# The last batch of a second attention: four score banks, two mix banks, and an earlier load of the shared down weights

### Which function is being tuned?

```python
def _L1_xattn_ref(hidden_states, encoder_hidden_states, Wq, Wk, Wv, Wo, q_norm_w, k_norm_w):
    ...
    q = (hidden_states @ Wq).reshape(B, S, N_HEADS, HEAD_DIM)          # 16 heads of 128
    k = (encoder_hidden_states @ Wk).reshape(B, S_enc, N_KV_HEADS, HEAD_DIM)   # 4 heads
    v = (encoder_hidden_states @ Wv).reshape(B, S_enc, N_KV_HEADS, HEAD_DIM)
    q = rms_norm(q, q_norm_w)
    k = rms_norm(k, k_norm_w)
    k = jnp.repeat(k, groups, axis=2)
    v = jnp.repeat(v, groups, axis=2)
    scores = jnp.einsum('bqhd,bkhd->bhqk', q, k) * scale
    probs = jax.nn.softmax(scores, axis=-1)
    out = jnp.einsum('bhqk,bkhd->bqhd', probs, v)
    out = out.reshape(B, S, N_HEADS * HEAD_DIM)
    return out @ Wo
...
# x = x + tanh(g) * attention_0(layernorm(x), ctx)
# x = x + tanh(g) * ternary_ffn(layernorm(x))
# x = x + tanh(g) * attention_1(layernorm(x), ctx)      <- the stage of the change
# x = x + tanh(g) * experts(layernorm(x))               32 routed, top 6, and one shared (two halves)
```

### What was edited?

In the last batch (b = 15), the scores of groups 2 and 3 go to the two projection banks, which no projection uses any more, and TensorE makes the scores of all four groups ahead of the rest of the step. Groups 1 and 3 of the last batch transpose and mix in the feed-forward layer's bank `ps_f`, groups 0 and 2 in `ps_mix`, and the transpose of a group waits for the bank read two groups earlier. The load of the shared experts' down weights moves from the start of the expert block to batch 3 of the middle block, and its buffer lives in both. To make room, `product` is dropped: the feed-forward layer multiplies in place in `curve`, and the wait of `curve_of` is one count later.

```diff
@@ -803,7 +803,6 @@
         x_int_t = sb("x_int_t", [P, KD, P], BF16)
         curve = sb("curve", [P, 2, PIECE])
-        product = sb("product", [P, 2, PIECE])
@@ -842,6 +841,13 @@
         ps_f_bf = ps_f[:, :].bitcast(BF16)
 
+
+        def score_bank(b, g):
+            return ps_proj[g % 2] if b == NB - 1 and g >= 2 else ps_score[g % 2]
+
+        def mix_bank(b, g):
+            return ps_f if b == NB - 1 and g % 2 else ps_mix
+
@@ -904,6 +910,7 @@
                 elif b == 3:
                     sp.dma_start(keep.shared_gu[:, :, :, :], w.gu[EXPERTS:].rearrange("e (k p) n -> p e k n", p=P)).then_inc(shared_in, 16)
+                    sp.dma_start(keep.shared_down[:, :, :, :], w.down_e[EXPERTS:].rearrange("e (k p) n -> p e k n", p=FH)).then_inc(shared_in, 16)
@@ -1000,9 +1007,12 @@
                 if g == 0:
                     pe.wait_ge(turned_read, NP * (b + 1))
-                after(pe, probs_ready, GROUPS * b + g - 1)
+                if b == NB - 1 and g >= 2:
+                    pe.wait_ge(normed_ready, NP * NB)
+                else:
+                    after(pe, probs_ready, GROUPS * b + g - 1)
                 for h in range(SHARE):
-                    mm = pe.matmul(ps_score[g % 2][:, h * P:(h + 1) * P], q_t[:, b % 2, g, h * P:(h + 1) * P], k_t[:, b % 2, g, :],
+                    mm = pe.matmul(score_bank(b, g)[:, h * P:(h + 1) * P], q_t[:, b % 2, g, h * P:(h + 1) * P], k_t[:, b % 2, g, :],
@@ -1010,15 +1020,19 @@
                 pe.wait_ge(weights_ready, n + 1)
 
-                after(pe, out_read, n)
+                if b == NB - 1 and g:
+                    pe.wait_ge(out_read, n - 1)
+                    pe.wait_ge(f_done, NB)
+                else:
+                    after(pe, out_read, n)
                 for h in range(SHARE):
-                    mm = pe.transpose(ps_mix[:, h * P:(h + 1) * P], probs[:, g % 2, h, :], keep.identity[:, :])
+                    mm = pe.transpose(mix_bank(b, g)[:, h * P:(h + 1) * P], probs[:, g % 2, h, :], keep.identity[:, :])
                 mm.then_inc(w_turned, 1)
 
             def mix(b, g):
                 n = GROUPS * b + g
                 pe.wait_ge(w_t_ready, n + 1)
-                pe.matmul(ps_mix[:, :], values[:, b % 2, g * P:(g + 1) * P], weights_t[:, g % 2, :],
+                pe.matmul(mix_bank(b, g)[:, :], values[:, b % 2, g * P:(g + 1) * P], weights_t[:, g % 2, :],
@@ -1035,13 +1049,14 @@
                 quant, up, down, first, second, third, fourth = stages(i)
                 if second is not None:
-                    score(second, 0)
+                    for g in range(GROUPS if first is None else 1):
+                        score(second, g)
                 if first is not None:
                     turn_x(first)
                     project(first, 0)
                     project_v(first)
                 for g in range(GROUPS):
-                    if second is not None and g + 1 < GROUPS:
+                    if second is not None and first is not None and g + 1 < GROUPS:
@@ -1110,14 +1125,14 @@
             def multiply(b, k):
                 dve.wait_ge(curve_ready, PIECES * b + k + 1)
-                dve.scalar_tensor_tensor(product[:, k % 2, :], curve[:, k % 2, :], 1.0, ps_f[:, 0:PIECE],
+                dve.scalar_tensor_tensor(curve[:, k % 2, :], curve[:, k % 2, :], 1.0, ps_f[:, 0:PIECE],
                                          ALU.add, ALU.mult).then_inc(hidden_ready, 1)
 
             def hide(b, k):
                 if k == 0:
                     after(dve, h_int_ready, 2 * b)
                 dve.wait_ge(hidden_ready, 2 * (PIECES * b + k) + 1)
-                dve.scalar_tensor_tensor(hidden[:, k * PIECE:(k + 1) * PIECE], product[:, k % 2, :], gate_scale[:, b % 2, 0:1],
+                dve.scalar_tensor_tensor(hidden[:, k * PIECE:(k + 1) * PIECE], curve[:, k % 2, :], gate_scale[:, b % 2, 0:1],
@@ -1171,7 +1186,7 @@
                 dve.wait_ge(score_ready, n + 1)
                 after(dve, probs_ready, n - 1)
-                dve.tensor_reduce(bias[:, g % 2, :], ps_score[g % 2][:, :].rearrange("p (h m) -> p h m", h=SHARE), AX, ALU.max,
+                dve.tensor_reduce(bias[:, g % 2, :], score_bank(b, g)[:, :].rearrange("p (h m) -> p h m", h=SHARE), AX, ALU.max,
@@ -1190,7 +1205,7 @@
                 dve.wait_ge(w_turned, n + 1)
                 after(dve, out_ready, n - 1)
-                dve.tensor_copy(weights_t[:, g % 2, :], ps_mix[:, :]).then_inc(w_t_ready, 1)
+                dve.tensor_copy(weights_t[:, g % 2, :], mix_bank(b, g)[:, :]).then_inc(w_t_ready, 1)
@@ -1308,7 +1323,7 @@
                 act.wait_ge(gu_ready, PIECES * b + k + 1)
                 act.wait_ge(gates_ready, b + 1)
-                after(act, hidden_ready, 2 * (PIECES * b + k) - 3)
+                after(act, hidden_ready, 2 * (PIECES * b + k) - 2)
@@ -1339,7 +1354,7 @@
                 after(act, w_turned, n - 1)
                 for h in range(SHARE):
-                    op = act.activation(probs[:, g % 2, h, :], ps_score[g % 2][:, h * P:(h + 1) * P], ACT.Exp,
+                    op = act.activation(probs[:, g % 2, h, :], score_bank(b, g)[:, h * P:(h + 1) * P], ACT.Exp,
@@ -1376,7 +1391,7 @@
                         act.wait_ge(out_ready, n + 1)
                         after(act, merged, n - 1)
-                        act.activation(out_t[:, g % 2], ps_mix[:, :].rearrange("p (h n) -> p h n", h=SHARE), ACT.Copy).then_inc(out_read, 1)
+                        act.activation(out_t[:, g % 2], mix_bank(second, g)[:, :].rearrange("p (h n) -> p h n", h=SHARE), ACT.Copy).then_inc(out_read, 1)
@@ -1540,7 +1555,6 @@
         @block.sync
         def _(sp):
-            sp.dma_start(keep.shared_down[:, :, :, :], w.down_e[EXPERTS:].rearrange("e (k p) n -> p e k n", p=FH)).then_inc(shared_in, 16)
@@ -1572,7 +1586,7 @@
         @block.tensor
         def _(pe):
-            pe.wait_ge(shared_in, 16)
+            pe.wait_ge(shared_in, 2 * 16)
@@ -1644,8 +1658,6 @@
                     if first:
                         after(pe, y_read, y - 1)
-                    if j == 0:
-                        pe.wait_ge(shared_in, 2 * 16)
@@ -1902,11 +1914,11 @@
 
             keep.w_down = ctx.enter_context(nc.sbuf_tensor("w_down", [FH, EXPERTS, 2, D], F32, side="right"))
+            keep.shared_down = ctx.enter_context(nc.sbuf_tensor("shared_down", [FH, SHARED, 2, D], F32, side="right"))
             middle_layers(nc, keep, w, shared_in, weights_in)
         with ExitStack() as moe:
             sb = lambda n, shape, dt=F32: moe.enter_context(nc.sbuf_tensor(n, shape, dt))
             keep.w_gu = sb("w_gu", [P, EXPERTS, KE, 2 * FE])
-            keep.shared_down = sb("shared_down", [FH, SHARED, 2, D])
```

### What did one profiled run look like?

One profiled execution on the slowest core, in us unless ns is written; L12 is line 12 of the kernel. 1 busy time (PEld: TensorE's weight loads), 2 busy tenths in 40 slices (PEclk: granted clock), 3 DMA queues, 4 the chain that ended last, 5 costly groups with the idle time before them and its releaser, 6 DMA issues. The chain is left out here.

```text
span 1404.3 us, 25297 instructions
## 1 busy us (share of the span) xinstructions
PE 1241.6 (88%) x7208; PEld 793.4 (56%) x7208; DVE 827.7 (59%) x2197; ACT 639.2 (46%) x1769; POOL 625.2 (45%) x717
## 2 busy tenths in 40 slices
PE   2689989984589999999999999997999999999998
PEld 1234444431256666666656566665677777777776
DVE  6778888862356666667666666654433333433345
ACT  1156666773245554545555555543333333333332
POOL 4333434421233345545554445443315556655651
PEclk9999999996689999999999999999999999999999
DMA  8334444413997011020200000001936666666656
GB/s 300 95 97 115 111 101 104 106 35 94 352 351 244 5 48 51 28 66 29 68 22 25 25 29 28 25 24 41 343 89 105 107 105 108 106 106 105 109 90 194
DMA packets 140821, 146.91 MB, mean 105 GB/s; under 512 B 13523, under 2 KB 132915, under 8 KB 140435
## 3 DMA queue, kind: packets, MB, share of 16 engines
q1 hardware_dynamic: 116627, 114.74, 28.4%
q0 software_dynamic: 24064, 30.57, 12.9%
HBM read 68.70 MB, written 76.16 MB: 103 GB/s over the span
## 5 line engine op out<-in xcount | busy, mean ns | idle before, releaser
L1828 POOL DMA_INDIRECT token_sums<-h_results,h_rows x128 | 197.4, 1542 | 162.4 <-DVE h_results L1807 90.0
L525 ACT ACTIVATE probs<-ps_prob 128x512 f32<-128x512 f32 x256 | 148.9, 597 | 88.6 <-PE ps_prob L293 86.6
L448 DVE TENSOR_REDUCE top<-ps_score 128x2 f32<-128x512 f32 x256 | 169.2, 684 | 18.6 <-PE ps_score L293 16.4
L1660 PE MATMUL h_ps_gu<-w_gu,h_x_t 128*128 x512 | 172.9, 460 | 0.0
L1673 ACT ACTIVATE h_act_gate<-h_ps_gu 128x176 f32<-128x176 f32 x160 | 50.8, 318 | 258.9 <-PE h_ps_gu L1660 258.9
L1790 DVE TENSOR_TENSOR h_h<-h_ps_gu,h_act_gate 128x176 f32<-128x176 f32 x160 | 54.7, 342 | 157.0 <-ACT h_act_gate L1673 157.0
L1650 PE MATMUL h_ps_y<-w_down,h_h_t 88*128 x512 | 134.5, 385 | 0.0
L976 PE MATMUL g_ps_proj<-w_q,g_x_t 128*128 128x512 f32 x256 | 122.2, 600 | 9.6 <-ACT g_values L1359 9.6
L1031 PE MATMUL g_ps_x<-w_o,g_out_t 128*128 128x256 f32 x512 | 121.2, 380 | 0.7 <-ACT g_out_t L1379 0.7
L1342 ACT ACTIVATE g_probs<-g_ps_score,g_bias 128x128 f32<-128x128 f32 x256 | 90.7, 376 | 62.9 <-DVE g_bias L1174 62.9
L768 POOL DMA_INDIRECT expert_rows<-r_xn,r_send_row x96 | 99.6, 1037 | 38.8 <-issue 24.4
(11 more groups left out here) (221 smaller groups left out, 2512.4 us busy)
## 6 DMA issues: line engine op xcount, KB each, us to landing
expert_rows<-empty SPq DMA_DIRECT2D x3, 6800.0 KB, 45.7
h_rows<-expert_rows SPq DMA_DIRECT2D x128, 136.0 KB, 2.5
stack_scratch<-parts SPq DMA_DIRECT2D x192, 64.0 KB, 2.0
w_gu<-in_d_gu SPq DMA_DIRECT2D x32, 352.0 KB
q_stack<-stack_scratch SPq DMA_DIRECT2D x32, 192.0 KB, 3.3
k_stack<-stack_scratch SPq DMA_DIRECT2D x32, 192.0 KB, 4.2
expert_rows<-empty SPq DMA_DIRECT2D x1, 5848.0 KB, 24.1
w_down<-in_d_down SPq DMA_DIRECT2D x8, 704.0 KB
```

Of the source, the lines that this page charges most:

```text
L448: dve.tensor_reduce(top[:, b % 2, half, j, 2 * couple:2 * couple + 2], ps_score[j][:, :].rearrange("p (k n) -> p k n", k=2), AX, ALU.max). ...
L525: act.activation(probs[:, couple % 2, half, j], ps_prob[j][:, :].rearrange("p (k n) -> p k n", k=2), ACT.Exp, scale=float(HD0) ** -0.5).th ...
L1660: mm = pe.matmul(ps_gu[s % 2][:, 0:2 * FE].unsqueeze(1), x_t[:, (turns(s) - 1) % 2, k, :], up_weights(s, k), start=(k == 0), stop=(k == KE ...
L1828: pool.indirect_dma_start(keep.sums[n % 2][:, :], bass.IndirectOffsetOnAxis(ap=rows[:, n % ROWS_AHEAD, :].bitcast(U32)[:, ROW_TOKEN:ROW_TO ...
```

### What were the times without the change?

| | before |
|---|---|
| median of three executions | 1409.57 us |
| the profiled execution's own time | 1407.17 us |
| its span in the trace | 1404.3 us |
| TensorE busy (share of the span) | 1241.6 us (88%) |
| VectorE, ScalarE, GpSimd busy | 827.7, 639.2, 625.2 us |
| mean granted TensorE clock | 0.974 |

### What happened to the run time?

Run time stayed within half a per cent, down by 0.42%.

| | before | after |
|---|---|---|
| median | 1408.71 us (20 executions) | 1402.05 us (20 executions) |
| ratio, with its 95% interval | | 0.9958 (0.9943 to 0.9974) |
| profiled execution, its span | 1407.17 us, 1404.3 us | 1400.47 us, 1398.7 us |
| last step of the attention begins | 956.01 us | 953.70 us |
| last step, first score to last residual add | 27.47 us | 24.27 us |

A forecast was written before the change was run, and what follows sets the result against it. The prediction took the last attention step as bound by the engine-to-engine chain, not TensorE. Savings of 3.7 + 0.6 + 0.5 = 4.8 us, less 0.4 us for lower clock, gave 1405.2 us, range 1402.0 to 1409.0 us.

The forecast's parts named there:

- The step is bound by the chain between engines: Last step of second attention: TensorE busy only 5.41 of 7 us, then 10.50 of 14; savings reach the end whole.
- First wait: VectorE's maximum of group 2 waits for scores behind group 0's mix; made at once, 3.7 us saved, inherited by a transpose.
- Second wait: VectorE's maximum of group 3 in the last step waits 0.59 us for its scores; about 0.6 us saved.
- Third wait: Transpose of group 3 waits 0.78 us for its one bank's read; two banks save about 0.5 us.
- 0.4 us given back for the lower clock: Clock averaging 0.79 at 963 to 970 us may now fall on a mix or merge, costing some 0.4 us.
- The load and the multiplication in place give and cost nothing: Down weights' first use showed no wait; gate matmuls already wait for the later product, so neither changes the time.
- The way to the other side: Denser start changes TensorE's clock, rest of step at half speed: up to 10.5 us more, 1415.3 us; slower by over 0.5%: 0.05.

### Why was the prediction right, and which of its terms was off?

The main cause of the measured gain is the order of TensorE's work in the last batch of the second attention. Before, the scores of group 2 were made behind the mix of group 0. VectorE took their row maximum ahead of the division of group 1, so it stood idle for 3.68 us, and everything of group 1 waited with it. With only the scores made at once, the last step (first score to last residual add) took 25.06 us instead of 27.47 us, and the kernel's ratio was 0.9937 (0.9917 to 0.9957). With the second mix bank alone the step took 26.92 us and the ratio was 0.9999; with the load and the multiplication in place alone the ratio was 1.0007. The whole change gives a step of 24.27 us.

Point by point:

- *The step is bound by the chain between engines, and a microsecond saved in it reaches the end.* Right. The expert block behind it took 418.4 us before and 418.3 us after. Over all eight kernels that were profiled it took between 416.6 and 419.6 us, shortest where its first 4 us ran at a clock of 1.00.
- *First wait, 3.7 us, of VectorE for the scores of group 2, passed on to the transpose of group 1.* That transpose came 7.32 us after the first score instead of 11.10 us: 3.78 us, right as a sum. But not all of it was a wait for an order. 1.36 us of the 11.10 us were TensorE at the low clock: with transposes filling the idle gaps of the kernel before, and the clock at 1.00, the transpose came after 9.74 us. The order itself was worth 2.42 us. The prediction had the clock of 0.79 over this wait among its rows, and took the whole wait for order all the same.
- *Second wait, 0.6 us, of VectorE for the scores of group 3.* 0.64 us, right: the transpose of group 2 came 13.09 us after the first score instead of 17.51 us.
- *Third wait, 0.5 us, of the last group's transpose for its one bank.* Right where the clock was equal: from the transpose of group 2 to the last add, it took 9.96 us in the kernel before and 9.50 us in the kernel after, both with transposes filling TensorE's idle gaps: 0.46 us. The second mix bank alone shortened the step by 0.55 us.
- *0.4 us given back for the lower clock.* This is the term that was mis-sized. The low stretch did not vanish with the wait it lay in. It came again behind the next idle gap, of 2.15 us, and fell on the merge of group 1, which took 3.48 us instead of 1.89 us. It cost 1.68 us (24.27 us against 22.59 us with that gap filled). So the step won 3.78 + 0.64 + 0.46 - 1.68 = 3.20 us, and not 4.4 us. Counted at equal clock, the order and the banks were worth 26.12 - 22.59 = 3.53 us, and the clock took 0.33 us more than it had taken before (1.68 against 1.35 us). A loss of 0.4 us would have been near that, but only against a sum without the 1.36 us of low clock in the first wait.
- *The load and the multiplication in place give and cost nothing.* No difference was found: ratio 1.0007 (0.9975 to 1.0038). The interval leaves room for about 3 us; but the early scores gained 8.9 us without either of the two.
- *The way to the other side: the rest of the step at half speed, 10.5 us longer.* It did not come. The worst step seen was one of the old order, 31.95 us at a mean clock of 0.79.

The time, predicted as 1405.2 us (1402.0 to 1409.0), was 1402.05 us, just inside the range and 3.2 us below the likeliest case. That it lies inside is in part luck. The sum asked 1.2 us too much of the step (4.4 for 3.2 us). The kernel before took 1408.71 us in 20 executions, and not the 1409.57 us of three from which the prediction counted. And the gain by the ratio, 5.9 us (3.7 to 8.0), is 2.7 us above what the step gave, by something that the prediction did not name. In the two profiled executions 2.3 us of the difference had come about before the changed step, 1.6 us of them before the first matmul of the middle block (342.77 us against 341.15 us). The first attention, whose code is the same, waited 5.8 us in one and 3.0 us in the other for a small transfer. Before:

```profile
PE ps_score L293 <- DMA q_stack<-top_rows: 5.8, 8, 1.6
```

After (total us, times, longest):

```profile
PE ps_score L293 <- DMA q_stack<-top_rows: 3.0, 3, 1.8
```

Such differences come without any change of code. Four kernels have the code of the kernel before up to the last step, and began that step at 951.47, 956.01, 957.58 and 958.23 us; three have that of the kernel after, and began it at 951.87, 953.70 and 957.61 us.

For the executions as a whole, the mean granted clock goes with the surplus. Over 32 executions of the kernel before, taken beside the experiments, the span fell by about 0.9 us for each 0.001 of mean clock (correlation -0.89). The mean clock was 0.9703 there and 0.9725 in the 20 executions after, worth 2.0 us of the 5.2 us between the mean spans, which leaves about 3.3 us, the gain of the step. This is a correlation, and it does not close everywhere: for the early scores alone the same reckoning leaves 4.6 us, where their step gained 2.4 us. Why the clock was higher stays open. The idle gaps of that one step do not show as the reason: filling them in the kernel before put the step's clock at 1.00, while the kernel's mean clock was 0.9711 with and without the fill and its ratio 0.9999 (0.9981 to 1.0018). Chance between executions is not excluded; nor is it explained why the scores alone gained 8.9 us.

### What carries over to other kernels?

When a pipeline drains, buffers of the stages that are over become free. Look in the last step for work that waits only because its bank is used in turn, or because it stands in program order behind a chain it does not need. Here both together were worth 3.5 us at equal clock; the early scores alone took 2.4 us off the step, and a second bank for the mix alone 0.5 us. Before pricing a wait, read the granted clock under it: part of the wait may be the same work at the low clock, and here shortening the chain moved the slow stretch and did not remove it. A difference of a few microseconds in the whole time has to be looked for in the step's own timeline, since the kernel reached the changed step up to 6.8 us earlier or later with the same code. The step's timeline needs its clock beside it, since the old order of instructions took 27.47 us in one profiled execution and 31.95 us in another.

### What did the runs show of the hardware?

- An idle gap of TensorE of only 2.15 us was followed by 3.4 us at a granted clock of 0.50. Ten transposes of the identity in a gap of 2.15 us kept the step's clock at 1.00 in both kernels that had them, and the old order with its gaps filled had 1.00 too; the five kernels without a fill had 0.79 to 0.94. With eight more ahead of the experts, 16 matmuls and not 8 started in their first 4 us; but so they did in one of the seven kernels without these eight. In the Trainium skill's page "TensorE: Matmul & The Clock Gate", section "What's actually happening", the clock follows how busy the engine has been recently; the filled runs agree.
- The same order of instructions did not always get the same clock: the last step of the old order was granted 0.94 in one execution and 0.79 in another, for 27.47 us and 31.95 us. The second kernel differed only by the early load and the multiplication in place.
- With the two gaps filled the kernel took 1395.84 us, ratio 0.9921 (0.9895 to 0.9947), by work whose results nobody reads. Against the profiled execution of the kernel before, the step and the expert block account for 4.88 + 1.68 = 6.6 us of these 11.1 us. The step also began 4.1 us earlier (951.87 us against 956.01 us), where the filling changes nothing.
